# Attention with shifted scores eight steps behind, and the maxima's high part moved from ScalarE's queue

### What is the reference?

```python
def interfere(x):
    return x + 0.1 * amp[0] * jnp.einsum('bhsdi,hij->bhsdj', x, interference)
qh, kh, vh = (interfere(qh), interfere(kh), interfere(vh))
scores = jnp.einsum('bhqdm,bhkdm->bhqkm', qh, kh) / math.sqrt(dk)
weights = jax.nn.softmax(scores, axis=3)
out = jnp.einsum('bhqkm,bhkdm->bhqdm', weights, vh)
...
x = x + jnp.tanh(g_xattn[0]) * _L0_xattn_ref(_layernorm(x, axis=-1), ctx_4096, ctx_4096, ...)
x = x + jnp.tanh(g_ffn[0]) * _L0_ffn_ref(_layernorm(x, axis=-1), ...)
```

### What does the change do?

The lags of the shifted scores and of the weighing go from 9 and 10 steps to 8 and 9. The transpose of the maxima goes from the end of its step to behind the scores of that step, and so do the two halves of its split on ScalarE and VectorE. The transpose of the normalised output comes one step, not two, behind that of the output, at the end of the step. The two moves of the maxima's high part are issued by ScalarE at the end of its step; SyncE keeps the two of the low part.

```diff
--- before.py
+++ after.py
@@ -607,7 +607,7 @@
     MOVES = 4
     LOADS = 9
     RING = 8
-    T_LAG, PV_LAG = 9, 10
+    T_LAG, PV_LAG = 8, 9
     halves = D // BANK
     CH = BANK // P
     TERMS = 3 * KC
@@ -623,7 +623,7 @@
     AT["weigh"] = tuple(UQ * (n + 1) - 1 + PV_LAG for n in range(NQ))
     AT["copy_out"] = tuple(UQ * (n + 1) - 1 + PV_LAG for n in range(NQ))
     AT["turn_out"] = tuple(at + 1 for at in AT["copy_out"])
-    AT["turn_att"] = tuple(at + 2 for at in AT["turn_out"])
+    AT["turn_att"] = tuple(at + 1 for at in AT["turn_out"])
     AT["y"] = AT["turn_att"][-1] + 2
     AT["x1"] = (AT["y"] + Y_STEPS, AT["y"] + Y_PERIOD + Y_STEPS)
     AT["bias_x"] = tuple(at - 2 for at in AT["x1"])
@@ -772,11 +772,10 @@
             def place_maxima(b, n):
 
                 sp.wait_ge(m_lo, b * NQ + n + 1)
-                for part in range(2):
-                    for a in range(2):
-                        r = SR + 2 * part + a
-                        sp.dma_start(qp[n][r:r + 1, :, :, :].bitcast(F32).rearrange("a q c t -> a (q c t)"),
-                                     mT[n % 2][part][a * HALF:(a + 1) * HALF, :].bitcast(F32)).then_inc(m_in[n], 16)
+                for a in range(2):
+                    r = SR + 2 + a
+                    sp.dma_start(qp[n][r:r + 1, :, :, :].bitcast(F32).rearrange("a q c t -> a (q c t)"),
+                                 mT[n % 2][1][a * HALF:(a + 1) * HALF, :].bitcast(F32)).then_inc(m_in[n], 16)
 
             def load_x(b, s):
                 wait(sp, scaled, b - 1)
@@ -941,8 +940,8 @@
                 if d := unit_due(i, u, 0):
                     score(*d)
                 for n in range(NQ):
-                    if d := due(i, u, AT["turn_att"][n]):
-                        turn_att(d[0], n)
+                    if d := due(i, u, AT["turn_m"][n]):
+                        turn_m(d[0], n)
                 if d := unit_due(i, u, T_LAG):
                     shift(*d)
                 for h in range(halves):
@@ -953,10 +952,10 @@
                     if d := due(i, u, AT["weigh"][n]):
                         weigh(*d, n)
                 for n in range(NQ):
-                    if d := due(i, u, AT["turn_m"][n]):
-                        turn_m(d[0], n)
                     if d := due(i, u, AT["turn_out"][n]):
                         turn_out(d[0], n)
+                    if d := due(i, u, AT["turn_att"][n]):
+                        turn_att(d[0], n)
                 for h in range(halves):
                     if d := due(i, u, AT["turn_n"][h]):
                         turn_n(*d, h)
@@ -987,6 +986,15 @@
                     act.wait_ge(m_in[(n - 2) % NQ], (b + n // 2) * (16 * MOVES))
                 nc.scalar.activation(mT[n % 2][0][:, :], pR[0:2 * PAIRS * QC, 0, :], ACT.Copy).then_inc(m_hi, 1)
 
+            def place_maxima(b, n):
+
+                act.wait_ge(m_hi, b * NQ + n + 1)
+                wait(act, shifted, (b - 1) * UB + (n + 1) * UQ)
+                for a in range(2):
+                    r = SR + a
+                    act.dma_start(qp[n][r:r + 1, :, :, :].bitcast(F32).rearrange("a q c t -> a (q c t)"),
+                                  mT[n % 2][0][a * HALF:(a + 1) * HALF, :].bitcast(F32)).then_inc(m_in[n], 16)
+
             def copy_out(b, n):
 
                 act.wait_ge(summed, b * UB + (n + 1) * UQ)
@@ -1024,8 +1032,8 @@
 
             def step(i, u):
                 for n in range(NQ):
-                    if d := due(i, u, AT["turn_att"][n]):
-                        take_att(*d, n)
+                    if d := due(i, u, AT["turn_m"][n]):
+                        split_m(d[0], n)
                 for h in range(halves):
                     if d := due(i, u, AT["copy_n"][h]):
                         copy_n(d[0], h)
@@ -1040,8 +1048,10 @@
                 for n in range(NQ):
                     if d := due(i, u, AT["copy_out"][n]):
                         copy_out(d[0], n)
+                    if d := due(i, u, AT["turn_att"][n]):
+                        take_att(*d, n)
                     if d := due(i, u, AT["turn_m"][n]):
-                        split_m(d[0], n)
+                        place_maxima(d[0], n)
 
             rounds(act, step)
 
```

### Where does the old version spend its time?

One profiled execution on the slowest core, in us unless ns is written; L12 is line 12 of the kernel. 1 busy time (PEld: TensorE's weight loads), 2 busy tenths in 40 slices (PEclk: granted clock), 3 DMA queues, 4 the chain that ended last, 5 costly groups with the idle time before them and its releaser, 6 DMA issues. The chain is left out here.

```text
span 2476.4 us, 49313 instructions
## 1 busy us (share of the span) xinstructions
PE 2311.6 (93%) x17708; PEld 1998.0 (81%) x17708; DVE 1151.2 (46%) x2462; ACT 723.1 (29%) x1476; POOL 171.8 (7%) x272
## 2 busy tenths in 40 slices
PE   5999999999999599999947999999999999999997
PEld 4899999999999578888836777788888888888885
DVE  4222122112111434434254666766676666766664
ACT  3111111011011211211123444444444444444442
POOL 0000000000000000000010111011101111111101
PEclk9999999999999899999966999999999999999998
DMA  4222222222221423334244455555555555555541
GB/s 137 89 100 86 85 101 85 84 102 85 82 104 69 145 74 139 137 116 156 102 149 118 122 140 133 134 133 134 141 134 133 144 139 142 130 140 135 140 113 52
DMA packets 196802, 289.93 MB, mean 117 GB/s; under 512 B 32560, under 2 KB 134960, under 8 KB 196720
## 3 DMA queue, kind: packets, MB, share of 16 engines
q1 hardware_dynamic: 196192, 287.45, 40.0%
q10 hardware_dynamic: 528, 1.34, 0.2%
HBM read 185.92 MB, written 100.66 MB: 116 GB/s over the span
## 5 line engine op out<-in xcount | busy, mean ns | idle before, releaser
L1108 DVE TENSOR_REDUCE at_nmax<-at_pS 128x4 f32<-128x512 f32 x512 | 350.1, 685 | 171.7 <-PE at_pS L825 170.8
L981 ACT ACTIVATE at_probT<-at_pT 128x512 f32<-128x512 f32 x512 | 305.8, 597 | 218.0 <-PE at_pT L849 208.1
L849 PE MATMUL at_pT<-at_qp,at_kbd 100*128 100x128 f32 x2048 | 306.5, 273 | 6.6 <-DMA at_qp<-at_mT_lo 6.6
L825 PE MATMUL at_pS<-at_kbd,at_qp 96*128 96x256 f32 x1024 | 245.0, 322 | 60.8 <-DMA at_kbd<-k_lo 57.3
L849 PEld LDWEIGHTS at_pT<-at_qp,at_kbd 100*128 100x128 f32 x2048 | 278.7, 195 | 9.5 <-DMA at_qp<-at_mT_lo 8.0
L825 PEld LDWEIGHTS at_pS<-at_kbd,at_qp 96*128 96x128 f32 x1024 | 175.6, 203 | 113.9 <-issue 48.9
L281 ACT ACTIVATE kv_st_hi<-kv_pO,kv_bias_t 128x256 fp32r<-128x256 f32 x128 | 60.9, 476 | 630.4 <-PE kv_pO L445 630.4
L355 DVE SCALAR_TENSOR_TENSOR kv_st_lo<-kv_pO,kv_bias_t,kv_st_hi 128x256 fp32r<-128x256 f32 x128 | 62.1, 485 | 297.2 <-ACT kv_st_hi L281 297.2
L373 DVE TENSOR_TENSOR kv_st_n<-kv_pO,kv_bias_n 128x512 f32<-128x512 f32 x64 | 44.3, 692 | 299.5 <-PE kv_pO L455 299.5
L897 PE MATMUL at_pY<-wo_hi,at_att_hi 128*128 128x512 f32 x512 | 147.5, 410 | 1.2 <-DVE at_xr L1138 1.2
L445 PE MATMUL kv_pO<-kv_actT_hi,kv_w_hi 128*128 128x256 f32 x1024 | 146.0, 285 | 1.5 <-DVE kv_actT_lo L348 1.5
(11 more groups left out here) (135 smaller groups left out, 3612.0 us busy)
## 6 DMA issues: line engine op xcount, KB each, us to landing
at_qp<-q_hi SPq DMA_DIRECT2D x256, 128.0 KB, 3.0
at_kbd<-k_hi SPq DMA_DIRECT2D x512, 64.0 KB, 3.0
kv_x<-in_ctx_dram SPq DMA_DIRECT2D x32, 512.0 KB, 4.2
k_hi<-kv_st_hi SPq DMA_DIRECT2D x32, 512.0 KB, 2.8
k_lo<-kv_st_lo SPq DMA_DIRECT2D x32, 512.0 KB, 3.7
v_rows<-kv_st_n SPq DMA_DIRECT2D x32, 512.0 KB, 2.7
q_x<-in_x_dram SPq DMA_DIRECT2D x32, 512.0 KB, 8.1
q_hi<-q_st_hi SPq DMA_DIRECT2D x16, 1024.0 KB, 4.4
```

The costliest lines, as they stand in the source:

```text
L825: last = nc.tensor.matmul(pS[u % 2][:, 2 * j:2 * j + 2, :], qp[n][0:SR, q, c, :], kbd[n][0:SR, :, q, c, :], start=True, stop=True)
L849: last = nc.tensor.matmul(pT[u % 2][:, h, :], kbd[n][:, a, q, c, :], qp[n][:, q, c, :], start=True, stop=True)
L981: nc.scalar.activation(probT[u % RING][:, :, :], pT[u % 2][:, :, :], ACT.Exp).then_inc(exped, 1)
L1108: nc.vector.tensor_reduce(by_head[:, half * 2:half * 2 + 2, :, c], pS[u % 2][:, :, :].rearrange("p (j a) k -> p j a k", a=2), AX.X, ALU.ma ...
```

### How fast was the old version?

| what | before |
|---|---|
| median of 3 runs | 2470.24 us (2466.62 to 2470.4) |
| profiled execution: time, span | 2478.18 us, 2476.4 us |
| busy over the span: TensorE, VectorE, ScalarE | 93%, 46%, 29% |
| 1350 to 1700 us: TensorE, VectorE, ScalarE busy | 331.04, 226.24, 155.57 us; clock 0.99 |
| 1700 to 2400 us: TensorE, VectorE, ScalarE busy | 678.18, 478.44, 319.79 us; clock 0.99 |
| 2400 to 2476.4 us: TensorE busy | 59.55 us; clock 0.85 |
| DMA share in 1700 to 2400 us | 0.55, at 137 GB/s |

### What did the forecast say?

It took TensorE as the attention stage's limit, leaking time in waits for key loads: 2470 us, less 39 for those waits and 3 for the drain, plus 8 given back, made 2436 us, between 2423 and 2460 us.

### Faster or slower?

The kernel now needs 0.67% less time.

| what | before | after |
|---|---|---|
| median, all runs | 2474.57 us (7 runs, 2466.62 to 2483.47) | 2458.39 us (7 runs, 2452.52 to 2464.35) |
| ratio after / before | | 0.9933, 95% interval 0.9911 to 0.9955 |
| profiled execution, span | 2476.4 us | 2453.8 us |
| first to last score matmul of the stage | 1298.2 to 2412.1: 1113.9 us | 1298.2 to 2394.2: 1096.0 us |
| TensorE busy in that stretch; idle | 1058.2; 55.7 us | 1063.1; 32.9 us |

The kernel is faster by 16 us; the forecast was 34 us (2436 us against the 2470 us known then). Ahead of the attention stage nothing changed: the first score starts at 1298.2 us in both. Of the 22.6 us between the two profiled spans, 17.9 lie between the first and the last score and 4.7 in the drain.

What follows compares the result with a forecast made beforehand.

Steps and rivals of the forecast that it cites:

- TensorE's idle time is the wait for the key loads: Attention stage: waits for the next quarter's last key load, 18.2 and 20.9 us, hold nearly all of TensorE's 40.8 us idle.
- The quarter of 7.88 us: SyncE's queue per quarter: 4.14 us on nine loads and 2.71 us on four moves, of 7.88 us.
- its two stretches: Stretches of 350 and 700 us of the attention stage, with load waits in 56 of about 128 quarters.
- The 39.1 us are removed: Key-load waits go: buffers free about 2 us earlier, and SyncE's queue is relieved of 1.35 us a quarter.
- 8 us come back: Given back in attention: output transposes wait within one step for the maxima's low part, and ScalarE spends time issuing moves.
- strongest way to the other side: VectorE late with the low part; TensorE stands 0.6 us in 128 quarters, 77 against 42 us: 2505 us; slower 0.08.
- The moves keep their margin: The maxima lose one step, but their transpose moves near its step's start, so their landing should keep its margin.
- ScalarE spends 1.35 us a quarter on issuing: Issuing two moves of the maxima costs ScalarE 1.35 us a quarter, part of the reason for giving 8 us back.
- 3 us from a shorter drain: Drain at the end shorter by two steps, 3 us, an estimate from the pace.

### Why the prediction had the right cause and half of the gain

**The main cause of the outcome.** The change has two parts that work against each other. Two moves fewer in SyncE's queue are worth 40 us by themselves: the kernel before with only that, issued at the true end of ScalarE's step, took 2435.74 us against 2475.9 us. The shorter lags and the new order of the transposes, put on top, gave 22.7 us back, to 2458.39 us. They did so through TensorE's waits for VectorE, each of 0.7 us or less, at two transposes that now stand one step or less behind their input, and at the projection behind them. By the distances between the starts of the matmuls, these waits cost 45.1 us; the end of the load waits that were left made good a part of it. With these two transposes set further apart, and the lags and moves left as changed, the kernel took 2421.12 us.

**TensorE's idle time is the wait for the key loads, since SyncE's queue and the landing fill the time given: right.** Those waits were 38.1 us between 1350 and 2380 us before and none after. With only two moves a quarter taken out of SyncE's queue, that queue was early in 119 quarters there, against 65 of 118 before. The quarter of 7.88 us that the prediction goes by is a short one: 118 quarters in 1030 us make 8.7 us at the mean, and its two stretches hold about 120 of them, where it names 128.

**The 39.1 us are removed: right in kind, too small.** TensorE's recorded idle time is less than a wait costs: one wait recorded as 0.32 us put the next matmul off by 0.48 us. With only the moves changed the load waits fell by 22.1 us between the first and the last score, the waits for the moves by 5.3 us, and the time by 40. Of what the shorter lag adds no kernel shows the share by itself. The kernel with all three, the lag of eight, the moves on ScalarE and the transposes further apart, took 1054.8 us from the first to the last score, against 1113.9 us before: 59.1 us where 39.1 were put.

**8 us come back, from the output's transpose waiting within a step for the maxima's low part, and from ScalarE's issuing: the step that failed.** The first wait was foreseen; it is 9.6 us recorded, and setting that transpose one step later gained 24.6 us. The second was not: with the normalised output's transpose one step behind the output's, TensorE waits for VectorE in every second quarter, in those steps where no projection stands between the two (10.6 us in 59 waits). Setting it one step later gained 26.3 us. Both together, with the second back in its old place behind the scores, are 37.3 us where 8 were put. The gains of the two single steps don't add up: together they would be 51 us, since either of them also removes the wait of the first projection, 9 us. The prediction's "strongest way to the other side", TensorE waiting 0.6 us in each of 128 quarters because VectorE runs behind, had this mechanism; it came about at 41.2 us between the first and the last score, some 0.3 us a quarter. So two terms were too small, the gain by 20 us and what comes back by 29 to 33 us. That they partly cancel is luck: it is why 2458.39 us is no further from the 2436 us forecast.

**The moves keep their margin: right, and due to ScalarE's queue.** Waits for them were 0.4 us between 1350 and 2400 us after the change. With all four in SyncE's queue at the shorter lag they were 18.0 us, and the kernel took 2482.55 us, slower than before.

**ScalarE spends 1.35 us a quarter on issuing: right in size, but its price is one of place.** Where they were issued ahead of the output copy in two of four quarters, with the lags and the order as before, the two moves made TensorE wait 51.7 us, and that kernel took 2498.67 us; behind the copy they left no wait that TensorE shows. The change avoids this, since its output copy stands in another step than the moves.

**3 us from a shorter drain: near.** From the last score to the end 64.3 us became 59.6 us. With only the moves changed it is 61.9 us, so about half of these 4.7 us comes with the moves alone.

**Issue time and transfer time.** The Trainium skill, Trainium Kernel Development and Optimization, section "Key Constraints", says that issuing from several engines saves only the issue time, as all transfers run on the same DMA engines. The traces agree: with only the moves changed the low key loads took 2.7 us to land at the median against 2.8 before, so that the transfers are hardly faster. The Trainium skill, DMA: Bandwidth & Descriptors, section "Issuing engines are not separate DMA queues", calls that time usually small against the transfer. For one load the trace agrees, with 0.43 to 0.47 us from issue to issue against 2.8 to 3.1 us to landing. Nine in one queue add up, though: SyncE spent 4.14 us issuing them, as long as the last then took to land, 3.93 us.

**What stays open.** What the shorter lag is worth by itself once the queue is relieved. With the new order the lags of nine gave 2464.02 us, but with a wait of 16.4 us of their own. The fastest kernel (2421.12 us) has the lag of eight, an early transpose of the maxima and both distances. It is 19.5 us shorter between the first and the last score than the one with only the moves, and its recorded load waits there are 19.3 us less (15.9 against 35.2 us). So the gap between the two fits what was left of the load waits; whether the lag or the new order removed them was not taken apart. TensorE's busy time for the same matmuls ranges from 1038.5 us in the fastest to 1063.1 us in the changed kernel; most of these 24.6 us is the part of the changed kernel's waits that is not recorded as idle time, 20.8 us.

### What carries over to other kernels?

In a software pipeline in steps, a buffer that comes free one step earlier is paid for by dependencies that then have less than a step, and the steps differ in length: check each new distance against the shortest step that it falls in and against the longest instruction that can stand ahead of the producer on its engine. When an in-order DMA queue is late, take issues out of it first; it gained more here than the whole change did, and left no wait of TensorE where the issues came behind the copy that TensorE waits for. Price a wait of TensorE by the distance between the starts of its matmuls, as recorded idle time was half of it here.

### What did the runs show of the hardware?

- Two DMA issues of 4 KB each held ScalarE for 1.29 us, and the next activation started 1.57 us after the one before them ended, with nothing else to wait for that the profile shows.
- A wait of TensorE recorded as 0.32 us of idle time put the next matmul off by 0.48 us. Over a whole stage, removing 13.3 us of recorded waits gained 26 us, and removing 12.3 us gained 24.6 us.
- The small moves of 4 KB took about 0.65 us of issue each in SyncE's queue (0.63 to 0.66 us), more than the 0.43 to 0.47 us from one 64 to 128 KB load to the next.
